# A fused attention and feed-forward kernel: a ring of eight exponential tiles instead of six, and a rewritten TensorE order

**Profile.** The page is one execution under the profiler, slowest core; times in us unless marked ns, Lnnn a source line. Parts: engine busy times, 40 slices in busy tenths (PEclk is TensorE's granted clock), DMA queues, the critical chain, the costliest instruction groups (busy, mean ns, idle before and its releaser), DMA issues.

```text
span 160.2 us, 2767 instructions; the slowest of 8 cores (158.2 to 160.2 us)
## 1 busy us (share of the span) xinstructions
PE 151.9 (95%) x969; PEld 58.8 (37%) x969; DVE 79.1 (49%) x171; ACT 140.0 (87%) x150; POOL 44.2 (28%) x74
## 2 busy tenths in 40 slices
PE   6899999999999988999999999999999999999980
PEld 5576434334232324232332234423233323322270
DVE  0555629644652992415436941137355553333681
ACT  3135989999999999999999999999999999999710
POOL 6024149689940404040444040004000000000300
PEclk9999999999999999999999999999999999999998
DMA  4749910299999999970000000000000000000032
GB/s 104 191 66 225 336 40 0 67 112 109 126 117 115 118 118 114 121 75 4 0 0 0 0 6 0 0 0 0 4 0 0 0 4 0 0 0 0 4 78 65
DMA packets 9459, 9.29 MB, mean 58 GB/s; under 512 B 1121, under 2 KB 8674, under 8 KB 9186
## 3 DMA queue, kind: packets, MB, share of 16 engines
q1 hardware_dynamic: 9440, 9.07, 39.8%
q10 hardware_dynamic: 2, 0.00, 0.0%
HBM read 3.83 MB, written 0.52 MB: 27 GB/s over the span
## 4 chain that ended last, share of the span: by engine, by line
PE 86%; ACT 4%; DVE 4%; issue 3%; DVEq 0%; POOL 0%; ACTq 0%; POOLq 0%
PE accs L1257 34%; PE scores L1217 25%; PE accs L1207 6%; PE accs L1195 5%; ACT ring L630 3%; PE scores L1078 3%; PE accs L1102 2%; PE accs L1277 2%; PE accs L1182 1%; PE accs L1089 1%; PE scores L1102 1%; PE scores L1119 1%; DVE attn L877 1%; PE scores L1107 1%; PE accs L1072 1%
## 5 line engine op out<-in xcount | busy, mean ns | idle before, releaser
L630 ACT ACTIVATE ring<-scores,shift 128x1024 f32<-128x1024 f32 x128 | 131.4, 1177 | 2.1 <-PE scores L1217 2.0
L1257 PE MATMUL accs<-ring,values 128*32 128x512 f32 x512 | 66.7, 603 | 0.0
L1217 PE MATMUL scores<-queries,keys 64*128 64x512 f32 x256 | 49.9, 456 | 0.5 <-DVE keys L768 0.3
L1217 PEld LDWEIGHTS scores<-queries,keys 64*128 64x128 f32 x256 | 20.9, 184 | 45.5 <-ACT ring L630 37.7
L850 DVE SCALAR_TENSOR_TENSOR u_half<-accs,s_eighth,u_half 128x512 f32<-128x512 f32 x14 | 10.5, 751 | 18.9 <-PE accs L1207 18.9
L1257 PEld LDWEIGHTS accs<-ring,values 128*32 128x32 f32 x512 | 10.8, 108 | 22.3 <-issue 12.9
L558 POOL TENSOR_SCALAR y_hi<-y_sb 128x512 fp32r<-128x512 f32 x8 | 5.0, 631 | 50.2 <-DVE y_sb L839 50.2
L827 DVE TENSOR_SCALAR y_pre<-accs,cols,raised 128x512 f32<-128x512 f32 x8 | 6.5, 808 | 10.8 <-PE accs L1195 10.8
L830 DVE SCALAR_TENSOR_TENSOR y_pre<-accs,cols,y_pre 128x512 f32<-128x512 f32 x8 | 6.0, 752 | 10.8 <-PE accs L1195 10.4
L568 POOL TENSOR_TENSOR xn<-hT,hn 128x256 f32<-128x256 f32 x1 | 0.7, 734 | 38.3 <-DVE hn L855 38.3
L559 POOL TENSOR_TENSOR y_lo_f<-y_sb,y_hi 128x512 f16<-128x512 f32 x8 | 10.3, 1285 | 0.7
(11 more groups left out here) (130 smaller groups left out, 125.5 us busy)
## 6 DMA issues: line engine op xcount, KB each, us to landing
w_int<-fc_q SPq DMA_DIRECT2D x2, 1024.0 KB, 9.8
keys<-q_hi SPq DMA_DIRECT2D x12, 128.0 KB, 7.5
keys<-q_lo SPq DMA_DIRECT2D x12, 128.0 KB, 8.5
queries<-q_hi SPq DMA_DIRECT2D x12, 64.0 KB, 7.1
queries<-q_lo SPq DMA_DIRECT2D x12, 64.0 KB, 8.5
out_cols<-xn SPq DMA_DIRECT2D x4, 128.0 KB, 2.4
xT<-x_cols SPq DMA_DIRECT2D x1, 384.0 KB, 5.0
x_in<-x_rows SPq DMA_DIRECT2D x1, 384.0 KB, 5.7
```

What stands on the lines that cost most here:

```text
L630: act.activation(ring[:, n % RING, :], score_ps[n % SCORE_SLOTS], ACT.Exp, bias=0.0 if again else shift[:, g:g + 1], scale=SCALE)._wait_ge ...
L1217: mm = pe.matmul(target[:, b * QT:(b + 1) * QT], keys[half, g, c, :], queries[half, g, 4 * h:4 * h + 4, :].rearrange("p c n -> p (c n)"), ...
L1257: mm = pe.matmul(acc_ps[g % 2][q * VW:(q + 1) * VW, :], values[:, g, c, :], ring[:, (2 * t + q // 2) % RING, q % 2 * QT:(q % 2 + 1) * QT], ...
```

**Starting point.**

| | before |
|---|---|
| time, median of 3 runs | 161.7 us (161.39 to 180.54) |
| the profiled execution: its time / its span | 161.88 us / 160.2 us |
| TensorE matmul busy | 151.9 us (95%) |
| ScalarE busy | 140.0 us (87%) |
| of that, 128 exponentials (L630) | 131.4 us, 1177 ns mean of one |
| VectorE / GpSimd busy | 79.1 us (49%) / 44.2 us (28%) |
| weighing matmuls (L1257) / score matmuls (L1217) | 66.7 us / 49.9 us |
| spans of the eight cores | 158.2 to 160.2 us |

**Reference program.**

```python
xn = layernorm(x)
q  = xn @ wq.T + bq                      # reshaped (not transposed) to 16 heads; keys and values are q too
attn = softmax(qh @ qh.T / sqrt(256)); s = (attn @ qh) @ wu.T + bu
h = layernorm(xn) * gamma + beta
z = silu(h @ dequant(fc1_q) + b1) @ dequant(fc2_q) + b2
x = x + s * silu(xn + 0.5 * z)
```

**Patch.** The ring has eight places: six in the memory where it was (`ring_first`, beside the weights' early copies), two in a tensor of their own (`ring_rest`), picked by a small function. The scratch of dynamic DMAs is set to 1024. `PE_ORDER` is replaced; both strings hold 128 S, 64 P and 45 X, and the assertion now compares with a ring of eight. The old string allows up to six halves scored and not yet weighed when a weighing starts, the new one up to eight. The last X stands ahead of three S and four P in the old string, and ahead of one S and four P in the new one.

```diff
-RING = 6
+RING = 8
+RING_BEHIND_WEIGHTS = 6
...
 PE_ORDER = (
-    "SSSSSSXPPSSXSSPXSSPXSSPPSSSXPSSXPXSSPSSXSPSSXPSSXPSSXPSSXPSSPSSX"
-    "PSSPPSXSSPSSXPSSPXSXSSPSSXPSSPPSSSXPSSXPSSXPSSXSPSXPSSXSPXSSPSPS"
-    "PSSXSPSSPXSPSSXSSPXSSPSSPPSXSSPXSSSPXSSPXSSPSSPXSSPXSSPSSPPSSSXP"
-    "SXSSPPSSXPSSXSPSSXPSSXSPXSSPSSXPSSXPSXSPSSPPP"
+    "SSSSSSXSPXSSPXSSPSSXPSSPXSSSXPXSSPPSSSXPSXSSPPSSXPSSXPSSXSPSSSXP"
+    "PSSSPSPXSSPSSXPSXSSPPSSXSSXSPXSSPPSSXSPXSPSSXPSSXPSSXSPXSSPPSSSP"
+    "SPSSXPSXSSPPSSXSSXPSSPSXSSPXSSPXSSPSXSSPPSSSXPSSXSPPSSSPPSSPSXSS"
+    "PPSXSSPXSSPXSSPSXSSPXSSPXSSPSSXPSSXSPSSXSPPPP"
 )
...
-    nc = bass.Bass("TRN2", target_bir_lowering=False, num_devices=NCORES)
+    nc = bass.Bass("TRN2", target_bir_lowering=False, num_devices=NCORES, dynamic_dma_scratch_size=1024)
...
-        ring = sb("ring", [P, RING, 2 * QT])
+        ring_first = sb("ring_first", [P, RING_BEHIND_WEIGHTS, 2 * QT])
...
+        ring_rest = sb("ring_rest", [P, RING - RING_BEHIND_WEIGHTS, 2 * QT])
...
+        def ring(n):
+
+            slot = n % RING
+            if slot < RING_BEHIND_WEIGHTS:
+                return ring_first[:, slot, :]
+            return ring_rest[:, slot - RING_BEHIND_WEIGHTS, :]
...
-                act.activation(ring[:, n % RING, :], score_ps[n % SCORE_SLOTS], ACT.Exp,
+                act.activation(ring(n), score_ps[n % SCORE_SLOTS], ACT.Exp,
...
-                                   ring[:, (2 * t + q // 2) % RING, q % 2 * QT:(q % 2 + 1) * QT], start=(c == 0), stop=(c == CH - 1),
+                                   ring(2 * t + q // 2)[:, q % 2 * QT:(q % 2 + 1) * QT], start=(c == 0), stop=(c == CH - 1),
```

**After the run.** The edit cost 0.71% of the run time.

The changed kernel took 162.7 us (median of 6 runs, 162.18 to 163.0) against 161.46 us before (6 runs). The ratio is 1.0071, with a 95% interval of 1.0056 to 1.0086: slower by 0.7%, about 1.15 us. (The ratios leave out executions of about 180 us, one of them here at 180.54 us; where such an execution lists its cores, those of one die show a lower TensorE clock, 0.82 to 0.92 of full speed in one of 180.17 us.)

A forecast was written before the change was run, and what follows sets the result against it. The prediction took ScalarE's exponentials to bound the kernel between the first and the last. From 161.7 us it took 1.2 of returned waits and added 1.1 at the end, for 161.6 us, range 160.6 to 162.8.

The forecast's parts named there:

- What bounds the loop, ScalarE: Between first and last exponential ScalarE is the limit, busy 9.95 of 10 us; TensorE's work waits for exponentials.
- The waits given back, 1.2 of 2.0 us: In the exponentials' stretch, scores further ahead of weighing give back 1.2 of ScalarE's 2.0 us of waits.
- One of the five waits: At the start, one of ScalarE's five waits for scores lies ahead of the first exponential, out of the ring's reach.
- the 0.52 us of the tanh: At the end, the gate's second tanh falls behind the last exponential, so the exponentials end 0.52 us earlier.
- the prediction's own way to slower: No wait returns, moved side work opens 2.0 us of new waits, tail costs 1.1: 164.8 us; over 2% slower 0.06.
- The end, +1.1 us net: Behind the last exponential, tanh, gate and first group's result delay the last normalisation: 0.89 us net, about 1.1 with range check.
- The sum: Whole kernel: 161.7 us less 1.2 of waits plus 1.1 at the end gives 161.6 us.
- the forecast of no change: Whole kernel: 161.6 us against 161.7 before; chance of staying within 2% 0.91.

**Why the prediction was right about what the end waits for, and wrong in its sum.**

The main cause of the loss is the place of one ScalarE instruction. The last piece of side work (X) in TensorE's new order puts the second tanh of the gate behind the last exponential, and VectorE's queue then holds the last normalisation behind gate, range check and first group's result: it starts 3.36 us behind the last exponential instead of 1.33. Moved there alone in the kernel before, the tanh made it 1.4 us slower (ratio 1.0086); with that last piece of side work two halves of scores earlier, the changed kernel took 161.03 us instead of 162.7, and was faster than the kernel before (ratio 0.9959).

- **What bounds the loop, ScalarE: right.** It is busy 9.95 of 10 us in a middle window before and 9.81 after. With eight ring places and the old order its waits for scores were the same five, 2.0 us, and the kernel took the same time, 161.32 us.
- **The waits given back, 1.2 of 2.0 us: the step that failed.** The forecast argued that scores now stand further ahead of the weighing. One of the five waits did lie ahead of the first exponential, as it assumed. The other four, 1.59 us, are gone from their places. In the kernel before they stood ahead of exponentials 7, 15, 46 and 47:

```profile
21.22 8.33 ACT L630 ACTIVATE ring<-scores,shift 128x1024 f32<-128x1024 f32 x8 [0.47 <-PE scores L1217]
29.95 3.12 ACT L630 ACTIVATE ring<-scores,shift 128x1024 f32<-128x1024 f32 x3 [0.40 <-PE scores L1217]
...
63.31 1.11 ACT L630 ACTIVATE ring<-scores,shift 128x1024 f32<-128x1024 f32 x1 [0.36 <-PE scores L1217]
64.78 4.13 ACT L630 ACTIVATE ring<-scores,shift 128x1024 f32<-128x1024 f32 x4 [0.36 <-PE scores L1217]
```

  But the new order has two waits elsewhere, ahead of exponentials 16 and 21, 1.04 us together (median of the cores). ScalarE's timeline in the changed kernel shows them:

```profile
30.69 1.11 ACT L639 ACTIVATE ring_rest<-scores,shift 128x1024 f32<-128x1024 f32 x1 [0.62 <-PE scores L1226]
...
36.24 2.12 ACT L639 ACTIVATE ring_first<-scores,shift 128x1024 f32<-128x1024 f32 x2 [0.40 <-PE scores L1226]
```

and TensorE's, in the same kernel, what it did ahead of them:

```profile
29.59 0.63 PE L1191 MATMUL accs<-ident,hn 128*128 128x128 f32 x4 [0.57 <-DVEq L806]
30.15 0.96 PE L1226 MATMUL scores<-queries,keys 64*128 64x512 f32 x6
...
33.18 0.73 PE L1226 MATMUL scores<-queries,keys 64*128 64x512 f32 x4
33.84 1.06 PE L1266 MATMUL accs<-ring_first,values 128*32 128x512 f32 x8
34.73 1.04 PE L1266 MATMUL accs<-ring_rest,values 128*32 128x512 f32 x8
35.70 0.96 PE L1226 MATMUL scores<-queries,keys 64*128 64x512 f32 x6
```

  At the first, a piece of side work (L1191) itself waited 0.57 us for VectorE, with the next scores behind it in the queue; at the second, two weighings stood in a row. In both, TensorE was away from scores while ScalarE used up the three score places. A count of how far scores stand ahead of the weighing shows neither. So the net gain in waits is 0.55 us, and apart from the 0.52 us of the tanh that left the stretch of exponentials, this stretch became only 0.42 us shorter. New waits were the prediction's own way to slower, there at 2.0 us with no old wait given back. How much of the gain hangs on the depth of the ring and how much on the order is not shown: the old order uses six places, and the new one needs eight.
- **The end, +1.1 us net: right in what waits for what, too small.** The tanh, the gate, the check and the two operations of the first group's result were named, and the normalisation was to start about 1.6 us later against the exponentials. It starts 2.03 us later. From start to start on the slowest core the tanh, counted from the last exponential's end, took 0.55 us, the gate 0.61, the check 0.52, the two operations 0.93 and 0.75, together 3.36. The forecast had 0.74, 0.69, about 0.2, 0.46 and 0.84. The term most mis-sized is the first operation, which was busy 0.46 us before and 0.89 us now; the check was taken about 0.3 us too short, and three busy times counted in full, though these instructions overlap with their neighbours, were together 0.36 us too long.
- **From the normalisation to the end of the span.** The span behind the last exponential grew by 2.05 us, 1.53 net of the tanh's 0.52. That this equals the 2.03 us is partly chance: VectorE's last operation ends 1.80 us later (7.47 us behind the last exponential instead of 5.67), as before TensorE's last projection had waited its turn on TensorE, and about 0.25 us more passes from there to the end (3.28 instead of 3.03), for a cause that no run here shows.
- **Why 0.89.** VectorE's multiplication (L928) starts at 151.75, behind GpSimd's of the next group (L577, 151.64 to 152.36), and ends at 152.64, 0.28 us behind the end of that. The second operation, a sum (L929), ends at 153.51, 0.28 behind the end of GpSimd's second (153.23). Run with no GpSimd operation beside it, behind the normalisation, L928 took 0.38. Before, the gate came early, and GpSimd's first operation was nearly over when VectorE got there. GpSimd in the kernel before, at its end:

```profile
150.12 0.73 POOL L568 TENSOR_TENSOR xn<-hT,hn 128x256 f32<-128x256 f32 x1 [38.27 <-DVE hn L855]
...
150.93 0.79 POOL L570 TENSOR_TENSOR xn<-xn,xT 128x256 f32<-128x256 f32 x1
```

  There VectorE's two end at 151.13 and 152.01, 0.28 and 0.29 us behind these. The Trainium skill, SBUF — State Buffer, section "Who interferes with whom", says that a VectorE instruction with two SBUF inputs contends with a GpSimd instruction that reads SBUF, that the lock on the ports they share is exclusive, and that the order of issue decides which of the two is blocked. The four ends here agree: each time GpSimd's started first, and VectorE's ended behind it. The other way round less shows: GpSimd's second operation started while VectorE's multiplication still ran and took 0.79 us, against 0.72 with the first group's result moved away.
- **The sum.** Forecast was -1.2 + 1.1, 0.1 us less than before; measured -0.42 + 1.53 = +1.11 us. Both terms were off to the same side, the waits by 0.78 us and the end by 0.43. The 162.7 us lies inside the range of 160.6 to 162.8, but only by the range's width: the forecast of no change does not hold.

**What to carry to other kernels.**

When an order of work is rewritten for one engine, find out what else is placed by it: here one letter near the string's end also set where ScalarE's last tanh and so VectorE's whole tail stand. What stood in VectorE's queue behind the last exponential counted nearly in full (the normalisation 2.03 us later, VectorE's end 1.80), so late work that could have run earlier belongs ahead of the last long operation, and work that nobody waits for behind what ends the kernel. The latter can have its own price: with the first group's result computed behind the normalisation, VectorE ended about 1 us earlier, but more than half of that was lost again behind its end, where the stores are issued. A deeper buffer brings nothing where the order of work doesn't use it (ring of eight with the old order, 161.32 against 161.67 us); look first at what stands ahead of each wait of the bounding engine.

**What the runs showed of the hardware that was not expected.**

- A VectorE multiplication of 128x256 float32 from SBUF took 0.38 us alone and 0.89 us beside a GpSimd one of the same shape that had started 0.11 us earlier. With the first group's result moved behind the normalisation, the delay moved to what then ran beside GpSimd's second operation: the normalisation's multiplication, two operations of 128x128, took 0.86 us, against 0.46 us in the kernel before and in the changed one.
- The issue of a 128 KB store by the sync engine took about 0.4 us as a rule. With the first group's result moved behind the normalisation, the four stores followed each other more closely (on six cores the last started 1.9 us behind the first, against 4.0 in the changed kernel), and on every core one of the last two took 0.7 to 2.2 us to issue. What it waits for, no run here shows.
